# Where the block scales of a quantized attention are applied: fewer spreads on TensorE, products on GpSimd, plain fp32 expert downs

## The chip, the cores and the metric

One Trainium2 chip, all 8 of its cores, one batch row per core; the cores do not talk to each other. The metric is device time of the slowest core in microseconds (us), lower is better. TensorE (PE) multiplies matrices into PSUM, VectorE (DVE) and ScalarE (ACT) read and write PSUM and SBUF, GpSimd (POOL) works on SBUF, SyncE (SP) issues every transfer here.

## The reference

One decoder layer on x of 128 x 256 per core, all in fp32:

```python
x = x + attn(layernorm(x))       # 16 heads of 128; Wq, Wk, Wv, Wo = codes * repeat(scales, 32, axis=0)
x = x + wkv(decay, first, k=layernorm(x), v=ctx)       # a scan over the 128 positions
x = x + ffn(layernorm(x))        # one shared and 7 routed experts, top 3, silu(x W1) * (x Wg) @ W2
```

The four attention weights come as codes and as one scale for each block of 32 rows and each column, so every weight element needs one product with its scale before it is used. Experts have no scales.

## The kernel before, in words

**Tiling.** Heads are taken in four groups of four (g = 0 to 3). Each group needs four weight chunks of 128 x 1024 fp32 (512 KB): (g,Q), (g,K), (g,V), (g,O), sixteen in all. Twelve more hold the experts: eight `up` chunks (W1 and Wg of one expert) and four `down` chunks (W2 of two experts). SyncE loads them in the order of `LOADS` into fourteen stages `w_st` (L259 to L278); a load waits until its stage's last user is done.

**Scales.** The scale rows, four rows for 128 weight rows, come in two tables (`first_in`, `second_in`). For each chunk TensorE multiplies a 0/1 matrix with the table and so spreads the rows over 128 partitions in two PSUM banks (`spread_scales`, L709); VectorE multiplies the chunk by them in place, 512 columns at a time (`scale`, L491). `row_mul` counts these products and everyone who uses a chunk waits on it (`scaled`).

**Two ways to multiply.** Q, K and O weights go through plain fp32 products, which the trace shows as two passes each (`project_T` L722, `project_out` L765). V and expert weights go through `split_mm` (L686): ScalarE casts a chunk to fp32r (`high_part`, L360), GpSimd subtracts the cast from the original (`low_part`, L292), and three fp32r products replace one fp32 product.

**Order.** Every engine has its instructions in one order written out by hand; semaphores link them. Group g on TensorE: project Q, spread, project K, spread, transpose the probabilities of g-1, project the output of g-2, spread, scores of g, attend of g-1, spread, project V. VectorE for group g: `queries`, scale V, `keys`, scale O of g-1, scale next Q, `softmax_max`, `outputs` of g-1, scale next K, `softmax_norm`. The last group's softmax and outputs run in two halves (`turn`). GpSimd: the low parts of V and of the first five expert chunks, then `rstd_of(1)` (L287), the reciprocal root of the second layernorm's variance, two products for the scan, two low parts, `rstd_of(2)`, the other low parts. `rstd_of(1)` has the key transposes (L837), the scan and all that follows behind it.

**Experts.** TensorE follows `EXPERTS_TENSOR`: U is an up (six products of 512 columns), T transposes h, D is a down (six products of 256 columns). ScalarE casts each transposed h and VectorE subtracts to get its low part (`hT_low`, L659). The kernel warms TensorE with products whose result nobody reads (L777, L773).

Of the kernel before, what the change touches and what calls it, by code (L numbers as in the profile page):

```python
# [36 lines left out]
STAGE = 14  # L37
RING = 12
# [6 lines left out]
HIGH_G2, HIGH_G3, HIGH_KEYS, HIGH_X3 = 3, 5, 8, 11  # L45
LOW_V3, LOW_X2, LOW_Y = 2, 5, 7


HIGHS = (0, 1, 2, *(NG + l for l in range(HIGH_G2)), 3, *(NG + l for l in range(HIGH_G2, NFFN)))
LOWS = (0, 1, 2, *(NG + l for l in range(LOW_V3)), 3, *(NG + l for l in range(LOW_V3, NFFN)))  # L50
# [4 lines left out]
EXPERTS_VECTOR = "h1 L0 h2 h3 L1 L2 h4 L3 h5 L4 h6 h7 L5 L6 L7".split()  # L55
# [33 lines left out]
def decoder_layer(nc, first_in, consts, second_in, ctx_in, weights, out):  # L89
    with ExitStack() as stack:  # L90
# [15 lines left out]
        second = sb("second", [P, HALF + R_ALL])  # L106
        cst = sb("cst", [P, C_ALL])
        x, sc_raw = first[:, 0:D], [first[:, D:], second[:, 0:HALF]]
        row = second[:, HALF:]
# [3 lines left out]
        sc = [sb(f"sc{i}", [P, HALF], F32R) for i in range(2)]  # L113
# [41 lines left out]

        flat_hT = [spread[:, 16 + 8 * i:24 + 8 * i, :].rearrange("p a b -> p (a b)") for i in range(2 * HS)]
        hT = [[tiles(t) for t in flat_hT[2 * i:2 * i + 2]] for i in range(HS)]
# [15 lines left out]
        first_ld, cst_ld, second_ld, ctx_ld = (sem(n) for n in ("first_ld", "cst_ld", "second_ld", "ctx_ld"))  # L173
# [28 lines left out]
        up_psum, th_s, zg_s, h_s, hT_psum, h_hi, h_lo, y2_psum, out_s = (sem(n) for n in (  # L202
            "up_psum", "th_s", "zg_s", "h_s", "hT_psum", "h_hi", "h_lo", "y2_psum", "out_s"))
# [54 lines left out]
        def _(sp):  # L258
# [24 lines left out]
        def _(pool):  # L283
# [5 lines left out]
            def low_part(i):  # L289
                pool.wait_ge(w_hi, HIGHS.index(i) + 1)  # L290
# [6 lines left out]

            pool.memset(ident[:], 0.0).then_inc(pool_cst, 1)
# [53 lines left out]
        def _(act):  # L352
# [49 lines left out]
            for g in range(NG):  # L402
# [7 lines left out]
                if g == 2:  # L410
                    high_parts(0, HIGH_G2)
# [543 lines left out]
```

## Time and profile before

| | |
|---|---|
| median of the runs shown | 89.32 us (89.30 to 89.33) |
| the profiled execution | 88.89 us, span 86.8 us on the slowest core |
| spans and mean granted clock of the cores | 86.1 to 86.8 us, 0.999 to 1.000 |
| busy: PE, DVE, ACT, POOL | 78.7, 57.3, 38.9, 48.3 us |
| share of the last chain: PE, DVE, POOL, ACT | 69%, 17%, 4%, 2% |
| HBM read | 15.64 MB |
| attention, last pass of its last projection begins | 54.5 us |
| second layernorm's rstd | 55.85 us |
| first expert product, end of the last | 64.1 us, 84.2 us |

The span is the time from the first to the last instruction; the profiled execution's own time is 2.1 us more. An engine's busy time is not a bound by itself: the chain says which engine the end waited for, stage by stage.

### The profile page before, as it was taken

What the parts mean: (1) busy time and instruction counts of PE and PEld (TensorE: products, weight loads), DVE (VectorE), ACT (ScalarE), POOL (GpSimd) and SP (SyncE); (2) the same over time, 40 slices, a digit from 0 to 9 for tenths busy, and PEclk for the clock granted to TensorE, in tenths of its full rate; (3) what the DMA queues carried; (4) which work ended last, traced back from release to release, by engine and by line L of the source; (5) the groups of instructions that cost most, each with busy time, mean ns of one, the idle gap of its engine ahead of it and who ended that gap; (6) DMA issues with size and microseconds to landing.
All of it is one profiled execution on the core that took longest, in us unless ns stands there. A gap on an engine that the chain in (4) does not pass through costs nothing.

```text
span 86.8 us, 1435 instructions; the slowest of 8 cores (86.1 to 86.8 us)
## 1 busy us (share of the span) xinstructions
PE 78.7 (91%) x485; PEld 68.2 (79%) x485; DVE 57.3 (66%) x126; ACT 38.9 (45%) x91; POOL 48.3 (56%) x42
## 2 busy tenths in 40 slices
PE   2999986899799999999999999999699899999980
PEld 2997964698598999989999679778388578988970
DVE  2378549589879587795864933539945998637640
ACT  6212104290607234079885749349423742533500
POOL 4049903960460007202999999409969999970000
PEclk9999999999999999999999999999999999999999
DMA  2999989999999999999934999100000000000001
GB/s 31 240 191 327 345 272 349 321 302 354 304 368 378 332 330 340 340 366 330 293 125 104 296 213 313 76 0 0 0 0 0 0 0 0 0 0 0 0 8 60
DMA packets 5046, 15.85 MB, mean 183 GB/s; under 512 B 688, under 2 KB 944, under 8 KB 5040
## 3 DMA queue, kind: packets, MB, share of 16 engines
q1 hardware_dynamic: 5040, 15.77, 57.6%
q8 instruction: 4, 0.07, 0.3%
q14 instruction: 2, 0.02, 0.1%
HBM read 15.64 MB, written 0.13 MB: 182 GB/s over the span
## 4 chain that ended last, share of the span: by engine, by line
PE 69%; DVE 17%; issue 5%; POOL 4%; ACT 2%; DVEq 0%; POOLq 0%; ACTq 0%
PE q_ps L722 8%; PE k_ps L722 8%; PE w_ps L765 7%; PE w_ps L686 6%; PE bc_ps L709 6%; PE bc_ps L777 5%; PE v_ps L686 4%; PE t_ps L755 4%; PE q_ps L686 3%; DVE w_st L491 3%; PE bc_ps L686 3%; POOL w_s0l L292 3%; PE s_ps L739 3%; PE k_ps L686 2%; ACT w_s0h L360 1%
## 5 line engine op out<-in xcount | busy, mean ns | idle before, releaser
L491 DVE TENSOR_TENSOR w_st<-w_st,bc_ps 128x512 f32<-128x512 f32 x26 | 16.6, 680 | 2.3 <-PE bc_ps L709 1.8
L709 PE MATMUL bc_ps<-sc,spread 128*128 128x512 f32 x26 | 9.3, 438 | 0.5 <-DVE w_st L491 0.5
L292 POOL TENSOR_TENSOR w_s2l<-w_st,w_s2h 128x1024 fp32r<-128x1024 f32 x2 | 4.8, 2377 | 7.8 <-ACT w_s2h L360 7.8
L722 PEld LDWEIGHTS q_ps<-xnf,w_st 128*128 128x128 f32 x64 | 7.7, 191 | 0.7 <-issue 0.4
L371 ACT ACTIVATE s_ps<-s_ps,nmx 128x128 f32<-128x128 f32 x14 | 4.7, 338 | 7.1 <-DVE nmx L509 6.2
L765 PE MATMUL w_ps<-w_st,oT 128*128 128x256 f32 x32 | 7.9, 379 | 0.0
L722 PEld LDWEIGHTS k_ps<-xnf,w_st 128*128 128x128 f32 x64 | 7.7, 191 | 0.3
L722 PE MATMUL q_ps<-xnf,w_st 128*128 128x128 f32 x64 | 7.9, 276 | 0.0
L722 PE MATMUL k_ps<-xnf,w_st 128*128 128x128 f32 x64 | 7.8, 275 | 0.0
L292 POOL TENSOR_TENSOR w_s1l<-w_st,w_s1h 128x1024 fp32r<-128x1024 f32 x2 | 4.8, 2378 | 3.8 <-ACT w_s1h L360 3.8
L292 POOL TENSOR_TENSOR w_s0l<-w_st,w_s0h 128x1024 fp32r<-128x1024 f32 x2 | 4.8, 2380 | 3.7 <-ACT w_s0h L360 3.7
L765 PEld LDWEIGHTS w_ps<-w_st,oT 128*128 128x128 f32 x32 | 5.7, 190 | 0.6
L777 PE MATMUL bc_ps<-ident 128*128 128x128 f32 x22 | 4.6, 398 | 1.7 <-POOL ident L302 1.7
L777 PEld LDWEIGHTS bc_ps<-ident 128*128 128x128 f32 x22 | 4.4, 308 | 1.7 <-POOL ident L302 1.7
L773 PE MATMUL bc_ps<-sc,spread 128*128 128x512 f32 x21 | 5.4, 405 | 0.0
L292 POOL TENSOR_TENSOR w_s4l<-w_st,w_s4h 128x1024 fp32r<-128x1024 f32 x1 | 2.4, 2376 | 5.2 <-ACT w_s4h L360 5.2
L287 POOL TENSOR_TENSOR rstd<-veps,mhalf 128x1 f32<-128x1 f32 x3 | 2.2, 723 | 5.0 <-DVE veps L466 5.0
L292 POOL TENSOR_TENSOR w_s3l<-w_st,w_s3h 128x1024 fp32r<-128x1024 f32 x2 | 4.8, 2380 | 0.0
L709 PEld LDWEIGHTS bc_ps<-sc,spread 128*128 128x128 f32 x26 | 4.0, 190 | 0.9 <-issue 0.9
L773 PEld LDWEIGHTS bc_ps<-sc,spread 128*128 128x128 f32 x21 | 3.9, 188 | 0.8
L739 PEld LDWEIGHTS s_ps<-kT,qT 128*128 128x128 f32 x28 | 3.7, 191 | 0.3
L497 DVE SCALAR_TENSOR_TENSOR qT<-q_ps,bq 128x512 f32<-128x512 f32 x4 | 2.7, 687 | 1.9 <-PE q_ps L722 1.9
(261 smaller groups left out, 198.0 us busy)
## 6 DMA issues: line engine op xcount, KB each, us to landing
w_st<-weights SPq DMA_DIRECT2D x26, 512.0 KB, 12.9
w_st<-weights SPq DMA_DIRECT2D x4, 256.0 KB, 6.0
second<-second_in SPq DMA_DIRECT2D x1, 391.0 KB, 10.9
first<-first_in SPq DMA_DIRECT2D x1, 384.0 KB, 3.2
ctxT<-ctx_in SPq DMA_DIRECT2D x1, 128.0 KB, 16.1
out<-first SPq DMA_DIRECT2D x1, 128.0 KB, 1.7
cst<-consts SPq DMA_DIRECT2D x1, 33.0 KB, 6.3
```

The costliest lines, as they stand in the source:

```text
L292: pool.tensor_tensor(lo[:], whole(i)[:], hi[:].bitcast(F32), ALU.subtract).then_inc(w_lo, 1)
L371: a = act.activation(at, at, ACT.Exp, bias=nmx[:, i:i + 1], accum_out=rsum[:, i:i + 1])
L491: dve.tensor_tensor(half, half, spread_banks(c)[k][:], mult).then_inc(row_mul, 1)
L497: dve.scalar_tensor_tensor(qT[:], heads(q_ps[:]), SCALE, bias, mult, add).then_inc(q_done, 1)
L686: mm = pe.matmul(out_, l[a], r[b], start=start and n == i == 0, stop=stop and n == len(passes) - 1 and i == len(pairs) - 1)
L709: pe.matmul(spread_banks(c)[k][:], lhs, sc[c // TABLE][:], start=True, stop=True).then_inc(bc_psum, 1)
L722: mm = pe.matmul(ps[:, i * S:(i + 1) * S], w[:, at:at + DH], xnf[:, kt], start=kt == 0, stop=kt == KT - 1)
L739: mm = pe.matmul(scores_at(g, i), qT[:, i], kT[:, i], start=True, stop=True)
L755: mm = pe.matmul(o[:, i - some.start], v_sb[g % 2][:, i], pT[:, i], start=True, stop=True)
L765: mm = pe.matmul(w_ps[:, 0:D], oT[g % 2][:, i], w[:, at[i]:at[i] + D], start=False, stop=g == NG - 1 and i == GH - 1)
L773: pe.matmul(bc_ps[1][:], lhs, sc[0][:], start=True, stop=True)
L777: pe.matmul(bc_ps[1][:, 0:P], ident[:], ident[:], start=True, stop=True)
```

## The change

Sixteen chunks are scaled in three ways instead of one.

- **Spread, as before:** six chunks (`SPREADS`), those of groups 0 and 1 without O. One table is left. The spread for (1,V) moves ahead to group 0.
- **Repeated in memory:** for six chunks of `POOLED`, the host stores each scale 32 times, as a chunk of its own (index `OVER + m`), loaded like a weight. GpSimd multiplies (`multiply`).
- **Shuffled:** for four chunks (`SHUFFLES`) eight scale rows lie in each block of 32 partitions, and VectorE copies one of them to all 32. For (3,K) and (1,O) it writes SBUF and GpSimd multiplies; for (2,V) and (3,V) it writes PSUM and VectorE multiplies (`values`).

So GpSimd takes eight products in. The downs lose their high and low parts and become plain fp32 products straight from the stages, two per expert; only the eight ups are split. O of group 0 is projected after the attend of group 1. Stages grow to 17, the ring of parts shrinks to 9. The tables' second part becomes two loads (`rows`, `shuf_in`), the context is loaded after (3,V) instead of (2,V).

```diff
+OVER = 4
+LOADS = [(0, Q), (0, K), (0, V), (1, Q), (1, K), (1, V), (2, Q), (2, OVER + Q), (2, K), (2, OVER + K), (2, V), (0, O),
+         (0, OVER + O), (3, Q), (3, OVER + Q), (3, K), (1, O), (3, V), (2, O), (2, OVER + O), (3, O), (3, OVER + O)]
+SPREADS = [(0, Q), (0, K), (0, V), (1, Q), (1, K), (1, V)]
+SHUFFLES = [(3, K), (1, O), (2, V), (3, V)]
+POOLED = [(2, Q), (2, K), (0, O), (3, Q), (3, K), (1, O), (2, O), (3, O)]
-STAGE = 14
-RING = 12
+STAGE = 17
+RING = 9
-HIGH_G2, HIGH_G3, HIGH_KEYS, HIGH_X3 = 3, 5, 8, 11
-LOW_V3, LOW_X2, LOW_Y = 2, 5, 7
+HIGH_G3, HIGH_KEYS, HIGH_X3 = 2, 4, 7
+LOW_X2, LOW_Y = 3, 5
...
@@ scaled @@
-            eng.wait_ge(row_mul, 2 * (load_of(g, m) + 1))
+            if (g, m) in POOLED:
+                eng.wait_ge(pool_mul, POOLED.index((g, m)) + 1)
+            else:
+                eng.wait_ge(row_mul, 2 * ([*SPREADS, *SHUFFLES[2:]].index((g, m)) + 1))
...
@@ SyncE @@
                 if i == load_of(1, K):
-                    sp.dma_start(second[:], second_in).then_inc(second_ld, 16)
-                elif i == load_of(2, V):
+                    sp.dma_start(row[:], rows).then_inc(row_ld, 16)
+                elif i == load_of(1, V):
+                    sp.wait_ge(rows_clear, 1)
+                    for b in range(P // BLK):
+                        sp.dma_start(shuf_rows[b * BLK:b * BLK + 2 * len(SHUFFLES)], shuf_in[b]).then_inc(shuf_ld, 16)
+                elif i == load_of(3, V):
                     sp.dma_start(ctxT[:], ctx_in).then_inc(ctx_ld, 16)
...
@@ GpSimd @@
+            def multiply(g, m):
+                c = load_of(g, m)
+                loaded(pool, c)
+                if (g, m) in SHUFFLES:
+                    n = SHUFFLES.index((g, m))
+                    pool.wait_ge(shuffled, 2 * (n + 1))
+                    by = shuf[n]
+                else:
+                    loaded(pool, load_of(g, OVER + m))
+                    by = stage(load_of(g, OVER + m))
+                pool.tensor_tensor(stage(c)[:], stage(c)[:], by[:], ALU.mult).then_inc(pool_mul, 1)
...
             pool.memset(tri[:], 1.0).then_inc(pool_cst, 1)
+            pool.memset(shuf_rows[:], 0.0).then_inc(rows_clear, 1)
...
             low_part(1)
+            multiply(2, Q)
+            multiply(2, K)
+            multiply(0, O)
             low_part(2)
-            low_parts(0, LOW_V3)
+            multiply(3, Q)
+            multiply(3, K)
+            multiply(1, O)
             low_part(3)
-            low_parts(LOW_V3, LOW_X2)
+            multiply(2, O)
+            multiply(3, O)
+            low_parts(0, LOW_X2)
             rstd_of(1)
...
@@ ScalarE @@
             for g in range(NG):
                 if g:
                     high_part(g)
                     copy_pT(g - 1)
-                if g == NG - 1:
-                    high_parts(HIGH_G2, HIGH_G3)
                 softmax_exp(g)
                 copy_v(g)
-                if g == 2:
-                    high_parts(0, HIGH_G2)
             copy_pT(NG - 1)
+            high_parts(0, HIGH_G3)
             copy_pT(NG)
             high_parts(HIGH_G3, HIGH_KEYS)
...
@@ VectorE @@
+            def shuffle(g, m):
+                n = SHUFFLES.index((g, m))
+                dve.wait_ge(shuf_ld, 16 * (P // BLK))
+                for k in range(2):
+                    dve.stream_shuffle(shuf[n][:, k * HALF:(k + 1) * HALF], shuf_rows[:],
+                                       [2 * n + k] * BLK).then_inc(shuffled, 1)
+
+            def values(g):
+                c, n = load_of(g, V), SHUFFLES.index((g, V))
+                dve.wait_ge(shuf_ld, 16 * (P // BLK))
+                for k in range(2):
+                    dve.stream_shuffle(bc_ps[k][:], shuf_rows[:], [2 * n + k] * BLK).then_inc(shuf_bank, 1)
+                loaded(dve, c)
+                for k in range(2):
+                    dve.wait_ge(shuf_bank, 2 * (g - 2) + k + 1)
+                    half = stage(c)[:, k * HALF:(k + 1) * HALF]
+                    dve.tensor_tensor(half, half, bc_ps[k][:], mult).then_inc(row_mul, 1)
...
             for g in range(NG):
                 queries(g)
-                if g:
-                    scale(g, V)
                 keys(g)
-                if g:
-                    scale(g - 1, O)
-                if g < NG - 1:
-                    scale(g + 1, Q)
+                if g == 0:
+                    scale(1, Q)
+                elif g == 3:
+                    values(3)
                 softmax_max(g)
                 if g:
                     outputs(g - 1)
-                if g < NG - 1:
-                    scale(g + 1, K)
-                else:
-                    scale(g, O)
+                if g == 0:
+                    scale(1, K)
+                elif g == 1:
+                    values(2)
+                elif g == 2:
+                    shuffle(3, K)
                 softmax_norm(g)
+                if g == 0:
+                    scale(1, V)
+                elif g == 2:
+                    shuffle(1, O)
...
-            for step in EXPERTS_VECTOR:
-                {"h": gated, "L": hT_low}[step[0]](int(step[1]))
+            for e in range(1, EXP):
+                gated(e)
...
@@ TensorE @@
                 project_T(g, K, k_ps, k_psum, k_done)
-                if g:
-                    spread_scales(g - 1, O)
+                if g == 0:
+                    spread_scales(1, Q)
+                    spread_scales(1, K)
+                    project_v(0, lambda n: n == 1 and scores(0))
+                    spread_scales(1, V)
+                    continue
...
+                probs_T(g - 1)
+                if g == 3:
+                    project_out(1)
+                scores(g)
+                attend(g - 1)
+                if g == 2:
+                    project_out(0)
                 project_v(g)
...
             def down(e):
...
+                loaded(pe, FFN + down_load(e))
+                pe.wait_ge(h_cp, e + 1)
+                w = stage(FFN + down_load(e))
+                for kt in range(KT):
+                    at = e % 2 * HALF + kt * D
+                    mm = pe.matmul(w_ps[:, 0:D], hT[e % HS][:, kt], w[:, at:at + D], start=e == kt == 0,
+                                   stop=e == EXP - 1 and kt == KT - 1)
+                mm.then_inc(y2_psum, 1)
```

## Rows read from the trace of the kernel before

**Rows 1.** the page: TensorE's granted clock in 40 slices; shares of the chain by engine

```profile
PEclk9999999999999999999999999999999999999999
...
PE 69%; DVE 17%; issue 5%; POOL 4%; ACT 2%; DVEq 0%; POOLq 0%; ACTq 0%
```

**Rows 2.** chain of waits in order of time: start us, us, what

```profile
19.47 0.46 PE bc_ps L709 x2
...
30.37 1.78 PE k_ps L722 x16
...
33.11 1.73 PE w_ps L765 x8
...
41.19 1.78 PE k_ps L722 x16
...
52.74 2.17 PE w_ps L765 x10
...
55.85 0.58 POOL rstd L287
...
71.61 0.51 PE w_ps L686 x2
...
73.95 0.72 PE w_ps L686 x6
```

**Rows 3.** timeline of POOL: start us, us, instruction, idle time before it and releaser

```profile
0.79 0.20 POOL L298 MEMSET ident<- 128x128 f32 x1 [0.29 <-POOLq L948]
...
4.93 1.05 POOL L287 TENSOR_TENSOR rstd<-veps,mhalf 128x1 f32<-128x1 f32 x1 [3.04 <-DVE veps L466]
...
22.81 2.37 POOL L292 TENSOR_TENSOR w_s1l<-w_st,w_s1h 128x1024 fp32r<-128x1024 f32 x1 [3.80 <-ACT w_s1h L360]
...
40.58 2.38 POOL L292 TENSOR_TENSOR w_s4l<-w_st,w_s4h 128x1024 fp32r<-128x1024 f32 x1 [5.24 <-ACT w_s4h L360]
...
52.26 2.37 POOL L292 TENSOR_TENSOR w_s8l<-w_st,w_s8h 128x1024 fp32r<-128x1024 f32 x1
```

**Rows 4.** timeline of DVE

```profile
4.88 0.69 DVE L479 TENSOR_TENSOR sc<-first,sc 64x512 fp32r<-64x512 f32 x1
...
12.07 0.69 DVE L491 TENSOR_TENSOR w_st<-w_st,v_ps 128x512 f32<-128x512 f32 x1 [2.25 <-DMA w_st<-weights]
...
19.10 0.69 DVE L525 TENSOR_TENSOR probs<-s_ps,rinv 128x512 f32<-128x512 f32 x1
...
20.31 1.27 DVE L491 TENSOR_TENSOR w_st<-w_st,bc_ps 128x512 f32<-128x512 f32 x2
...
37.12 0.69 DVE L534 TENSOR_TENSOR oT<-t_ps,cst 128x512 f32<-128x512 f32 x1
...
43.01 0.69 DVE L503 TENSOR_TENSOR kT<-k_ps,cst 128x512 f32<-128x512 f32 x1 [0.37 <-PE k_ps L722]
...
70.75 0.48 DVE L654 SCALAR_TENSOR_TENSOR h<-th,we,k_ps 128x256 f32<-128x256 f32 x1
```

**Rows 5.** groups by line and shape: busy us, mean ns | idle before

```profile
L509 DVE TENSOR_REDUCE nmx<-s_ps 128x4 f32<-128x512 f32 x3 | 2.1, 685 | 0.9 <-PE s_ps L739 0.9
...
L328 POOL TENSOR_TENSOR first<-first,second 128x256 f32<-128x256 f32 x1 | 0.7, 737 | 0.0
```

**Rows 6.** timeline of ACT

```profile
21.61 1.05 ACT L360 CAST w_s1h<-w_st 128x1024 fp32r<-128x1024 f32 x1 [2.28 <-DVE w_st L491]
```

**Rows 7.** weight load L272 alone, stretch 10 to 10.5 us, with landing

```profile
L272 SPq DMA_DIRECT2D w_st<-weights x1: 560/560/560, 10.3 to 10.3; - x1
...
DMA to landing us min/median/max: 16.7/16.7/16.7
```

**Rows 8.** timeline of PE

```profile
58.21 3.23 PE L773 MATMUL bc_ps<-sc,spread 128*128 128x512 f32 x13
...
70.88 0.39 PE L686 MATMUL w_ps<-w_s8h,spread 128*128 128x256 f32 x2
```

**Rows 9.** tile bc_ps, 1 to 7 us: duration ns min/median/max

```profile
L777 PE MATMUL bc_ps<-ident x22: 274/421/581, 1.7 to 6.0; 128*128 128x128 f32 x22
```

More of the change, by code:

```diff
@@ L105, in decoder_layer @@
         first = sb("first", [P, D + HALF])
-        second = sb("second", [P, HALF + R_ALL])
+        row = sb("row", [P, R_ALL])
+        shuf_rows = sb("shuf_rows", [P, HALF])
+        shuf = [sb(f"shuf{i}", [P, CHUNK]) for i in range(2)]
         cst = sb("cst", [P, C_ALL])
-        x, sc_raw = first[:, 0:D], [first[:, D:], second[:, 0:HALF]]
-        row = second[:, HALF:]
+        x, sc_raw = first[:, 0:D], first[:, D:]
         ctxT = sb("ctxT", [P, KT, S])
@@ L112, in decoder_layer @@
         spread = sb("spread", [P, P // 2, BLK], F32R)
-        sc = [sb(f"sc{i}", [P, HALF], F32R) for i in range(2)]
+        sc = sb("sc", [P, HALF], F32R)
         w_st = [sb(f"w_st{i}", [P, CHUNK]) for i in range(STAGE)]
@@ L154, in decoder_layer @@
         h = [sb(f"h{i}", [P, D]) for i in range(HS)]
-        flat_hT = [spread[:, 16 + 8 * i:24 + 8 * i, :].rearrange("p a b -> p (a b)") for i in range(2 * HS)]
-        hT = [[tiles(t) for t in flat_hT[2 * i:2 * i + 2]] for i in range(HS)]
+        hT = [oT[0][:, 0:KT], oT[0][:, KT:GH], oT[1][:, 0:KT]]
         bc_ps = [bank(f"bc_ps{i}") for i in range(2)]
@@ L227, in scaled @@
         def scaled(eng, g, m):
-            eng.wait_ge(row_mul, 2 * (load_of(g, m) + 1))
+            if (g, m) in POOLED:
+                eng.wait_ge(pool_mul, POOLED.index((g, m)) + 1)
+            else:
+                eng.wait_ge(row_mul, 2 * ([*SPREADS, *SHUFFLES[2:]].index((g, m)) + 1))
         def whole(i):
-            return stage(load_of(i, V) if i < NG else FFN + i - NG)
+            return stage(load_of(i, V) if i < NG else FFN + UP_AT[i - NG])
         def scores_at(g, i):
@@ L389, in _ @@
             act.wait_ge(first_ld, 16)
-            act.copy(sc[0][:], sc_raw[0][:]).then_inc(sc_hi, 1)
+            act.copy(sc[:], sc_raw).then_inc(sc_hi, 1)
             act.wait_ge(xnT_psum, 1)
@@ L399, in _ @@
             high_part(0)
-            act.wait_ge(second_ld, 16)
-            act.copy(sc[1][:], sc_raw[1][:]).then_inc(sc_hi, 1)
             for g in range(NG):
@@ L772, in keep_warm @@
                 for _ in range(n):
-                    pe.matmul(bc_ps[1][:], lhs, sc[0][:], start=True, stop=True)
+                    pe.matmul(bc_ps[1][:], lhs, sc[:], start=True, stop=True)
             pe.wait_ge(pool_cst, 4)
@@ L801, in _ @@
                     pe.matmul(w_ps[:, 0:D], ident[:], x[:], start=True, stop=False)
-                if g:
-                    probs_T(g - 1)
-                if g > 1:
-                    project_out(g - 2)
-                if g < NG - 1:
-                    spread_scales(g + 1, Q)
-                if g:
-                    scores(g)
-                    attend(g - 1)
-                else:
-                    spread_scales(g + 1, K)
-                    project_v(g, lambda n: n == 1 and scores(g))
-                    continue
-                if g < NG - 1:
-                    spread_scales(g + 1, K)
-                else:
-                    spread_scales(g, O)
+                probs_T(g - 1)
[5 more added lines that the diff above has]
+                    project_out(0)
                 project_v(g)
@@ L919 @@
     loads = (q, k, v, o)
+    repeated = [np.repeat(a[f"L0_attn_w{c}_scales"], BLK, 0) for c in "qkvo"]
+    loads += (*(by_group(s) for s in repeated[:3]), by_head(repeated[3]))
     att = [loads[m][g] for g, m in LOADS]
@@ L930 @@
         NG, SCALE_ROWS, HALF))
-    scales = np.stack([rows_of[m][g] for g, m in LOADS]).reshape(2, P // 2, HALF)
+    scales = np.stack([rows_of[m][g] for g, m in SPREADS]).reshape(-1, HALF)
+    scales = np.concatenate([scales, np.ones((P // 2 - len(scales), HALF), scales.dtype)])
+    shuf = np.stack([rows_of[m][g] for g, m in SHUFFLES]).reshape(2 * len(SHUFFLES), P // BLK, HALF)
+    shuf = shuf.transpose(1, 0, 2)
     cols = [a[f"L0_attn_b{c}"].reshape(NH, DH).T for c in "qkv"]
@@ L935 @@
     cols += [a["L0_ffn_gate_w"].reshape(KT, P, NE).transpose(1, 0, 2).reshape(P, KT * NE)]
-    scales = np.concatenate([scales, scales], 1)
+    scales = np.concatenate([scales, scales])
     rows = np.concatenate([a["L0_attn_bo"], a["L0_ffn_gate_b"], a["L0_ffn_biases"]])
@@ L939 @@
         "consts": np.concatenate(cols, 1),
-        "second_in": np.concatenate([scales[1], np.tile(rows, (P, 1))], 1),
+        "rows": np.tile(rows, (P, 1)),
+        "shuf_in": shuf,
         "weights": np.concatenate([att, ffn]),
```

101 lines of the change are left out of this document (40 added, 61 removed).

## The prediction

> **What bounds the kernel now.** I read the page's shares first: TensorE carries 69% of the chain that ended last [rows 1], so in the attention stage its time is the kernel's until something else is made late. The chain in order of time shows what it does there: the fp32 projections of one chunk (1.78 us), spread pairs (0.46), an output projection (1.73) [rows 2]. GpSimd's timeline shows the slack that the change spends: value parts and expert parts come one at a time, after waits of 3.80 and 5.24 us in the rows shown. The row to keep in view is the rstd of the second layernorm at 55.85: in GpSimd's queue it stands behind the last low part before it (52.26, 2.37 long, so done at 54.63) [rows 2, 3]. GpSimd is in time by 1.2 us now.
>
> **What is removed.** Ten of sixteen chunks lose their spread pair on TensorE, 10 x 0.46 = 4.6 us, and their two products on VectorE, 1.27 a chunk [rows 2, 4]. That becomes time only where what replaces it is not late.
>
> **What GpSimd gets.** Eight products of 128 x 1024 fp32. No row shows one. The nearest are the low parts, same engine, width and number of inputs: 2.37 us, and 2.34 from start to start when nothing waits ((52.26 - 40.58)/5) [rows 3]. Those write fp32r, these fp32; an fp32 addition of 256 columns takes 0.737 [rows 5], hence (2.37 - 0.737)/768 = 2.1 ns a column, which leaves a fixed 0.2: the same line. I take 2.34; ends: 1.27, VectorE's time for these columns [rows 4], and 2.4.
>
> **GpSimd's queue up to the last keys.** The low part of (1,V) opens it. The products of (1,V) now follow the probabilities of group 0 (19.10, 0.69 long): 19.7 to 21.0, where they stood at 20.31 to 21.58. The cast came 0.03 and GpSimd 1.23 after their end [rows 3, 4, 6], so GpSimd starts at 22.2 instead of 22.81. Behind it: (2,Q), (2,K), (0,O), the low part of (2,V), (3,Q), (3,K). The seventh ends at 22.2 + 6 x 2.34 + 2.37 = 38.6. TensorE arrives at (3,K) about then: (2,K) is scaled at 22.2 + 2 x 2.34 + 2.37 = 29.2, and from there to the next key projection took 41.19 - 30.37 = 10.8 us, of which four spread pairs (1.8) go [rows 2]: 38.2. So these keys are projected from 38.6 to 40.4, still 2.6 us ahead of before. VectorE's new work fits under this: the two (3,K) shuffles follow the outputs of group 1, which came at 37.12, 5.0 after the keys' end (30.37 + 1.78); without the output projection moved behind them and two pairs, 2.7 is left [rows 2, 4]. (2,K) is projected at 31.0, so shuffles from about 34.3 to 35.5, wanted at 36.2: the narrowest cover here, 0.7.
>
> **Where it turns.** (3,V) is scaled on VectorE behind the addition of the last keys; before, ahead of it. Keys at 40.45, the next instruction 0.6 later, two shuffles, two products of together 1.27. A shuffle has no row; by VectorE's other passes over 512 columns (685 ns, 0.6 from start to start) I take 0.6; ends 0.48 (256 columns) and 1.27 (two passes) [rows 4, 5], the 512-column row being the nearest. Scaled at 43.5; cast and hand-over 1.23 as above: GpSimd starts that low part at 44.75, idle since (1,O) ended at 41. Queued behind this wait: (2,O), (3,O), three expert low parts, and then the rstd. Six steps: 44.75 + 5 x 2.34 + 2.37 = 58.8; rstd 0.58, ready at 59.4 against 56.43 [rows 2]. **Term one: +2.95 us.** Also behind (3,V): on ScalarE the copy of group 2's probabilities and the exponentials of group 3, on VectorE the maxima. They delay TensorE, whose last projections wait for (2,O) and (3,O) too; I put its last pass near 55.5 (54.91 before: 52.74 + 2.17 [rows 2]). GpSimd is busy until 58.8, so this costs nothing; without that cover it is 0.6.
>
> **Edits at nothing, with their cover.** Moving O of group 0, and two expert casts (about 2 us of ScalarE) between the copies of the two last halves of probabilities: the same 3.3 us from 55.5 to 58.8. Memory: 3.1 MB of repeated scales more, 0.2 less of the rest. Chunk 2 landed at 12.07, chunk 10 at 10.3 + 16.7 = 27.0 [rows 4, 7]: with 0.52 MB of other transfers between, 1.66 us a chunk. (0,O)'s repeated scales are chunk 12 now and land at 29.3, when GpSimd turns to them (22.2 + 3 x 2.34 = 29.2); chunk 7 lands at 21.0 for 24.5, chunk 9 at 24.3 for 26.9, chunk 14 at 32.6 for 33.9, chunk 15 at 34.3 for 36.2; (2,V), chunk 10, at 26.0, so scaled and cast by 28.5 for a low part due at 31.6. A few tenths may be lost. The context, now behind (3,V), lands near 38, long before the second layernorm. On SP each stage is released before its load's turn. The memset of 512 columns ahead of the identity takes under 4 x 0.20 us [rows 3]; VectorE waits 2.25 for chunk 2 until 12.07 [rows 4], which absorbs it.
>
> **The experts.** An output projection makes four products of 256 columns in 1.73, 0.43 each [rows 2]; a down has two: 0.87 against 0.72 for six fp32r passes [rows 2]. Seven downs: +1.05. The first one began at 70.88 and waited for VectorE's low part; its last passes, from 71.61, ended at 72.12 [rows 2, 8]. Now 70.88 to 71.75, and h1 is ready at 71.23 [rows 4]: -0.4. TensorE is in the chain from there on, so VectorE's and GpSimd's savings buy nothing. **Term two: +0.65.**
>
> **Sum.** +3.6 on the profiled execution's 88.89: 92.5. The median of the runs shown, 89.32, is 0.43 above that execution, so I name **92.9 us**.
>
> **A rule weighed.** GpSimd's first rstd took 1.05 us, from 4.93, while VectorE subtracted one SBUF tensor from another until 5.57; the second took 0.58 [rows 2, 3, 4]. So the two can stand in each other's way. The Trainium skill (SBUF — State Buffer, section "SBUF: two separate sides") puts GpSimd and VectorE's two-port modes or two-SBUF-input operations on one exclusively locked pair of ports; VectorE: DVE Perf Modes ("The perf-mode tier table") gives the shuffle a 1x program only. By these, shuffles run free and the sum stands; with a lock it would be rival 3's.
>
> **Rivals.** (1) *GpSimd's fp32 product is shorter than its difference into fp32r*; no row shows it at this width, the 256-column row speaks against it. Of the products up to (3,O) only four decide, since TensorE's 9.0 us between two key projections are a floor: (2,Q), (2,K), (2,O), (3,O). The loss falls under 1.8 us when each takes 2.34 - 1.8/4 = 1.9; at 1.27 they give back 4.3 and TensorE paces the rest: 89, not slower. (2) *TensorE loses its clock.* My schedule leaves it idle for about 1.8 us before the attend of group 2 (scores near 43.5, probabilities copied near 45.3), as long before (2,O) (value product near 47.7, (2,O) scaled at 49.5), and 2.2 before the key transposes. The granted clock is at 9 in all slices [rows 1], yet the first 22 passes, at the cold start, last 421 ns at the median and 274 at the least [rows 9]; what such an idle stretch does later on, no row tells. The 13 warming products after the key transposes (3.23 us [rows 8]) at half rate would end 2 to 3 us later, and y's products stand behind them: 95. The Trainium skill (TensorE: Matmul & The Clock Gate, Part 1) has an idle engine fall to 1.2 GHz; that is this mechanism. (3) *Shuffles and GpSimd block each other:* four shuffles up to (3,K), 0.6 each, push GpSimd by 2.4, or wait for its products: 95.3. (4) *The change does less than it says:* (3,V) is ready early. Then GpSimd runs its fourteen steps from 22.2 without the gap, to 55.0; rstd ready 55.6, 0.85 earlier than now; with the downs 89.1.
>
> **Chances and range.** Forecast 0.72; rival 1 0.08 (0.02 of it faster); rival 2 0.07; rival 3 0.05; rival 4 0.03; anything else 0.05 (0.02 faster, 0.02 within, 0.01 slower). A difference of 2% (1.8 us) is about what a measurement of this kernel can tell from no change. Faster: 0.04. Within 2%: 0.06 + 0.03 + 0.02 = 0.11. Slower: 0.85. The forecast's own range: products 0.3 shorter, -1.2; shuffles of 1.27, +1.3; with a few tenths of memory 91.5 to 94.5. To hold 8 in 10 it reaches to rival 2 and towards rival 1: 90.9 to 95.2.
>
> **What would show it.** Right: GpSimd without a gap from 22.2 to 41, a gap of 3 to 4 us ended by (3,V)'s cast, products of 2.3 to 2.4, rstd 3 us later, the last stretch 0.6 longer. Wrong: GpSimd waiting ahead of the rstd, as now; products well under 2.3; or (3,V) cast before 43.

## The result, and the profile after

The changed kernel took **94.14 us** at the median (11 runs, 93.05 to 97.52) against 89.32 for the kernel before (10 runs). The ratio is 1.049, with a 95% interval of 1.045 to 1.053, so it is slower by about 4.4 us; this ratio and all comparisons below leave out runs in which cores ran disturbed at a lower clock (with them, 94.14 / 89.32 is 1.054; without them the changed kernel took 93.05 to 94.14), and of e3's profiled execution the two cores, 0 and 1, to which that happened. The forecast was 92.9 us, slower: the sign held, and so did the mechanism of the larger term, but the size came out 1.2 us short of the median. The profiled execution took 93.59 us with a span of 91.9 on core 0 (before 88.89 and 86.8), so the profile has 5.1 us of span to explain, where the sum made 3.6.

The page of the changed kernel: busy times of PE and GpSimd, TensorE's granted clock in 40 slices, bytes read, shares of the chain that ended last.

```profile
PE 77.6 (84%) x449; PEld 66.0 (72%) x449; DVE 50.2 (55%) x118; ACT 34.2 (37%) x86; POOL 56.7 (62%) x46
...
PEclk9999999999999999999999999965999999999998
...
HBM read 18.59 MB, written 0.13 MB: 204 GB/s over the span
...
PE 29%; POOL 21%; DMA 18%; issue 12%; SPq 12%; DVE 3%; ACT 1%; POOLq 0%; ACTq 0%
```

Against [rows 1] TensorE's share of the chain fell from 69% to 29% and GpSimd's rose from 4% to 21%: the bound moved to the engine that took the products in. Another 30% are loads and their issue (DMA 18%, SPq 12%): on this core the chain passes through a wait for the repeated scales of (0,O), and all of it before 29.72 us is the way to their landing. The clock row shows a dip (6, 5) that was not there before.

GpSimd's timeline on core 0, from the low part of (1,V) to the rstd, with start, duration and, in brackets, the idle time before an instruction and what ended it; L322 is the product, L306 a low part.

```profile
22.17 2.36 POOL L306 TENSOR_TENSOR w_s1l<-w_st,w_s1h 128x1024 fp32r<-128x1024 f32 x1 [4.55 <-ACT w_s1h L389]
24.48 4.72 POOL L322 TENSOR_TENSOR w_st<-w_st 128x1024 f32<-128x1024 f32 x2
29.72 2.36 POOL L322 TENSOR_TENSOR w_st<-w_st 128x1024 f32<-128x1024 f32 x1 [0.52 <-DMA w_st<-weights]
...
34.34 2.38 POOL L322 TENSOR_TENSOR w_st<-w_st 128x1024 f32<-128x1024 f32 x1
36.68 4.70 POOL L322 TENSOR_TENSOR w_st<-w_st,shuf 128x1024 f32<-128x1024 f32 x2
45.46 2.37 POOL L306 TENSOR_TENSOR w_s3l<-w_st,w_s3h 128x1024 fp32r<-128x1024 f32 x1 [4.08 <-ACT w_s3h L389]
47.78 4.67 POOL L322 TENSOR_TENSOR w_st<-w_st 128x1024 f32<-128x1024 f32 x2
52.60 2.36 POOL L306 TENSOR_TENSOR w_s4l<-w_st,w_s4h 128x1024 fp32r<-128x1024 f32 x1 [0.15 <-ACT w_s4h L389]
...
59.59 0.57 POOL L301 TENSOR_TENSOR rstd<-veps,mhalf 128x1 f32<-128x1 f32 x1
```

This is the first term. A product lasts 2.36 to 2.38 and the next one starts 2.34 behind it, as was taken. The queue runs almost without a stop from 22.17 to 41.38, then stands idle for 4.08 us until (3,V)'s cast, and then has six pieces to do before the rstd, which starts at 59.59 with nothing idle before it. In [rows 3] the same queue had waited 3.80 and 5.24 for casts, and in the kernel before it also waited ahead of the rstd:

```profile
55.85 0.57 POOL L287 TENSOR_TENSOR rstd<-veps,mhalf 128x1 f32<-128x1 f32 x1 [1.23 <-DVE veps L466]
```

VectorE on the same core, around the last keys and around the rstd:

```profile
34.81 0.74 DVE L521 STREAM_SHUFFLE shuf<-shuf_rows 128x512 f32<-128x512 f32 x1
...
41.21 0.69 DVE L546 TENSOR_TENSOR kT<-k_ps,cst 128x512 f32<-128x512 f32 x1 [1.42 <-PE k_ps L761]
41.82 0.01 DVE L529 LOAD_MASK_SELECT bc_ps<-shuf_rows  x1
41.82 0.69 DVE L529 STREAM_SHUFFLE bc_ps<-shuf_rows 128x512 f32<-128x512 f32 x1
...
43.03 1.27 DVE L534 TENSOR_TENSOR w_st<-w_st,bc_ps 128x512 f32<-128x512 f32 x2
...
57.39 0.15 DVE L490 TENSOR_SCALAR veps<-mv 128x1 f32<-128x1 f32 x1
...
60.19 0.28 DVE L624 TENSOR_SCALAR lnx<-ident,rstd 128x128 f32<-128x128 f32 x1 [2.25 <-POOL rstd L301]
```

The rows from 41.21 to 43.03 are the way that puts (3,V) late (the first row, a shuffle for (3,K), is read further down): keys out of PSUM, two shuffles (the second starts at 42.43), two products, and only then ScalarE's cast (44.34). The last two show the cost: the rstd's input (`veps`) starts at 57.39 and the rstd could have started 0.2 later, but VectorE waited 2.25 for it.

### The profile page after: what moved, and what is told of

The parts are those of the page before. It is cut to its first block, busy times and chain, and to the rows that moved or that the text cites. A ratio compares the mean times of both kernels' runs of the same rounds, so it can differ in the third digit from the quotient of the medians.

```text
span 91.9 us, 1351 instructions; the slowest of 8 cores (90.7 to 91.9 us)
## 1 busy us (share of the span) xinstructions
PE 77.6 (84%) x449; PEld 66.0 (72%) x449; DVE 50.2 (55%) x118; ACT 34.2 (37%) x86; POOL 56.7 (62%) x46
## 3 DMA queue, kind: packets, MB, share of 16 engines
HBM read 18.59 MB, written 0.13 MB: 204 GB/s over the span
## 4 chain that ended last, share of the span: by engine, by line
PE 29%; POOL 21%; DMA 18%; issue 12%; SPq 12%; DVE 3%; ACT 1%; POOLq 0%; ACTq 0%
DMA w_st<-weights 18%; POOL w_st L322 12%; PE w_ps L923 8%; SPq L282 6%; PE bc_ps L728 5%; PE bc_ps L812 4%; PE q_ps L728 3%; POOL w_s4l L306 3%; POOL w_s5l L306 3%; POOL w_s6l L306 3%; SPq L288 2%; SPq L265 2%; PE k_ps L728 2%; PE k_ps L867 1%; ACT w_s4h L389 1%
## 5 line engine op out<-in xcount | busy, mean ns | idle before, releaser
L322 POOL TENSOR_TENSOR w_st<-w_st 128x1024 f32<-128x1024 f32 x6 | 14.1, 2370 | 0.5 <-DMA w_st<-weights 0.5
L804 PE MATMUL w_ps<-w_st,oT 128*128 128x256 f32 x32 | 8.0, 384 | 1.7 <-POOL w_st L322 1.7
L923 PE MATMUL w_ps<-w_st,oT 128*128 128x256 f32 x32 | 7.9, 379 | 0.0
L306 POOL TENSOR_TENSOR w_s1l<-w_st,w_s1h 128x1024 fp32r<-128x1024 f32 x2 | 4.8, 2376 | 4.5 <-ACT w_s1h L389 4.5
L804 PEld LDWEIGHTS w_ps<-w_st,oT 128*128 128x128 f32 x32 | 5.6, 190 | 2.7 <-issue 2.1
L306 POOL TENSOR_TENSOR w_s0l<-w_st,w_s0h 128x1024 fp32r<-128x1024 f32 x2 | 4.8, 2380 | 3.3 <-ACT w_s0h L389 3.3
L923 PEld LDWEIGHTS w_ps<-w_st,oT 128*128 128x128 f32 x32 | 5.8, 190 | 0.7
L794 PE MATMUL t_ps<-pT,v 128*128 128x128 f32 x28 | 4.0, 282 | 2.3 <-ACT pT L413 2.3
L812 PE MATMUL bc_ps<-sc,spread 128*128 128x512 f32 x21 | 5.8, 425 | 0.0
L794 PEld LDWEIGHTS t_ps<-pT,v 128*128 128x128 f32 x28 | 3.4, 191 | 2.9 <-ACT pT L413 2.9
L306 POOL TENSOR_TENSOR w_s3l<-w_st,w_s3h 128x1024 fp32r<-128x1024 f32 x1 | 2.4, 2367 | 4.1 <-ACT w_s3h L389 4.1
L812 PEld LDWEIGHTS bc_ps<-sc,spread 128*128 128x128 f32 x21 | 4.2, 208 | 0.8
L306 POOL TENSOR_TENSOR w_s2l<-w_st,w_s2h 128x1024 fp32r<-128x1024 f32 x2 | 4.8, 2382 | 0.0
L322 POOL TENSOR_TENSOR w_st<-w_st,shuf 128x1024 f32<-128x1024 f32 x2 | 4.7, 2378 | 0.0
```

Source lines behind the costliest of these rows:

```text
L306: pool.tensor_tensor(lo[:], whole(i)[:], hi[:].bitcast(F32), ALU.subtract).then_inc(w_lo, 1)
L322: pool.tensor_tensor(stage(c)[:], stage(c)[:], by[:], ALU.mult).then_inc(pool_mul, 1)
L794: mm = pe.matmul(o[:, i - some.start], v_sb[g % 2][:, i], pT[:, i], start=True, stop=True)
L804: mm = pe.matmul(w_ps[:, 0:D], oT[g % 2][:, i], w[:, at[i]:at[i] + D], start=False, stop=g == NG - 1 and i == GH - 1)
L812: pe.matmul(bc_ps[1][:], lhs, sc[:], start=True, stop=True)
L923: mm = pe.matmul(w_ps[:, 0:D], hT[e % HS][:, kt], w[:, at:at + D], start=e == kt == 0, stop=e == EXP - 1 and kt == KT - 1)
```

## The experiments

Each kernel is the changed one with the edit shown, unless another base is named. Beside the time I use three numbers from the profiles: when the rstd starts (mean of the eight cores), the time from the rstd's start to the first expert product (U0), on the core where it is longest, and from there to the start of the last addition.

```
run                           ratio to before          rstd, mean   rstd to U0, most   U0 to end
before                        1                        55.45        8.29               20.07 to 20.11
after                         1.049 [1.045, 1.053]     59.25        8.82               20.90 to 20.95
e1 rstd sooner                1.035 [1.026, 1.044]     57.57        8.29               20.90 to 20.95
e2 (3,V) early                1.008 [1.005, 1.012]     55.70        8.67               20.90 to 20.94
e3 downs alone                1.008 [1.003, 1.012]     55.71        8.29               20.91 to 20.94
e4 keep warm                  1.048 [1.041, 1.056]     59.29        9.00               20.91 to 20.95
e5 half products              1.017 [1.012, 1.022]     56.71        8.82               20.90 to 20.94
e6 = e2 + e1                  0.987 [0.983, 0.992]     54.29        8.29               20.90 to 20.95
e7 = e6 + order               0.985 [0.981, 0.990]     53.20        9.31               20.92 to 20.95
e8 = e7 + casts later         0.976 [0.971, 0.981]     53.17        8.29               20.90 to 20.95
e10 = e8 + (2,Q) first        0.970 [0.967, 0.974]     52.41        8.30               20.91 to 20.94
```

**e1: one expert low part less before the rstd.**

```diff
-LOW_X2, LOW_Y = 3, 5
+LOW_X2, LOW_Y = 2, 4
```

> The changed kernel with one expert low part moved from ahead of the second layernorm's rstd in GpSimd's queue to behind it (two ahead instead of three). Nothing is left out. Theory (the rstd is late because of what stands ahead of it on GpSimd): the rstd starts when its input is there, near 57.5 us instead of 59.6, TensorE's idle stretch ahead of the key transposes goes, 2.1 to 2.6 us less than the changed kernel, ratio to the kernel before 1.02 to 1.03. Rival (the 3 MB of added loads, or TensorE's clock, slow everything): no more than 0.5 us less, ratio 1.04 to 1.05.

Measured: 1.035 [1.026, 1.044]. The rstd now waits for its input instead of the other way round; GpSimd's row on core 2:

```profile
58.53 0.57 POOL L301 TENSOR_TENSOR rstd<-veps,mhalf 128x1 f32<-128x1 f32 x1 [0.33 <-DVE veps L490]
```

The mean start comes 1.7 us sooner and no further, because the attention itself ends late. So of the 3.8 us by which the rstd slipped, about half is GpSimd's queue behind the attention, and taking that away uncovers a late attention underneath. The time gave back 1.2 us, less than the 2.1 that were expected; the interval leaves both 1.03 and 1.04 open, so the start times decide. A part of the lateness is TensorE's clock: on cores 3, 4 and 5 it fell behind the wait for (2,O), where passes took 1.06 instead of 0.60, and their last pass came 0.3 to 0.7 later for it, 0.2 on the mean of the eight.

**e2: (3,V) scaled early.** Its two shuffles and products go behind those of (1,O), ahead of the last queries and keys.

```diff
 elif g == 2:
     shuffle(1, O)
+    values(3)
...
-elif g == 3:
-    values(3)
```

> The changed kernel with the scaling of (3,V) on VectorE moved from behind the addition of the keys of group 3 to the end of group 2. Theory (GpSimd's gap of 4 us ahead of (3,V)'s low part is caused by the place of that scaling): the gap falls to about 0.5 us, (2,O), (3,O), the three expert low parts and the rstd all come 3.5 us sooner; 3 to 4 us less than the changed kernel, ratio to the kernel before 1.00 to 1.015. Rival (GpSimd's length alone decides, the gap is filled by something else; or TensorE then waits): under 1 us less, ratio over 1.035.

Measured: 1.008. GpSimd on core 4:

```profile
42.00 2.35 POOL L306 TENSOR_TENSOR w_s3l<-w_st,w_s3h 128x1024 fp32r<-128x1024 f32 x1 [0.77 <-ACT w_s3h L389]
...
56.13 0.58 POOL L301 TENSOR_TENSOR rstd<-veps,mhalf 128x1 f32<-128x1 f32 x1
```

The gap shrinks from 4.08 to 0.77 and the mean rstd comes back from 59.25 to 55.70, within 0.25 of the kernel before. One place in VectorE's order was worth 3.6 us of the 4.4. The rstd still stands 2.2 behind its input.

**e3: the plain fp32 downs alone**, put into the kernel before; the high and low parts of the down weights are still made, but not read, and h's low part is left out, as in the change.

```diff
 def down(e):
-    split_mm(...)
+    mm = pe.matmul(w_ps[:, 0:D], hT[e % HS][:, kt], w[:, at:at + D], ...)
```

> The kernel before with only the downs changed to plain fp32 products straight from the stages (their high and low parts are still made, by ScalarE and GpSimd, but not used). Theory: the last stretch, from the first expert product to the end, is 0.65 to 0.85 us longer, ratio to the kernel before 1.006 to 1.010. Rival (the wait for VectorE's low part that goes is worth more than the longer passes): ratio 0.995 to 1.000.

Measured: 1.008, 0.7 us, and U0 to the end 20.91 to 20.94 instead of 20.07 to 20.11. What e2 gives back and what e3 costs make together the whole difference.

**e4: ten more products that keep TensorE busy while it waits for the rstd.**

```diff
-WARM_START, WARM_X1, WARM_X2, WARM_KEYS = 11, 2, 8, 13
+WARM_START, WARM_X1, WARM_X2, WARM_KEYS = 11, 2, 18, 13
```

> The changed kernel with 18 instead of 8 warming products between the last output projection and the key transposes, ten more of 0.23 us, which fill TensorE's idle stretch of 2.1 us there. Theory (after that idle stretch TensorE ran at a lower clock, which cost 0.5 us between the rstd and the first expert product): the key transposes take 0.7 us again instead of 1.2, granted clock 1.00 there, 0.4 to 0.6 us less than the changed kernel, ratio to the kernel before 1.040 to 1.046. Rival (the slower passes have another cause, or the lost time is hidden behind the scan): the same ratio as the changed kernel, 1.049.

Measured: 1.048, no change that can be measured. The key transposes on core 0 and on core 4:

```profile
59.51 0.68 PE L867 MATMUL k_ps<-lnx,probs 128*128 128x128 f32 x4
```

```profile
61.01 0.61 PE L867 MATMUL k_ps<-lnx,probs 128*128 128x128 f32 x4
```

All eight cores ran these four passes at full speed, where in the changed kernel three of the eight had not; in e2 and e5, which keep the idle stretch, the clock fell there on three and on four. So the slow passes go with the idle stretch before them. On core 4 the attention ended late, as its clock had fallen earlier, behind (2,O); there the extra products overran the rstd (59.19) and the transposes began 1.82 after it instead of 1.04, so that the cure cost more than the illness (9.00 from rstd to U0 against 8.82). The slowest core was another, core 5, where GpSimd waited 1.16 for the scales of (0,O). The time did not show the 0.5 us that a profile row gives to the clock; its interval is too wide to rule it out.

**e5: GpSimd multiplies 512 of each 1024 columns**; the other half stays unscaled.

```diff
-pool.tensor_tensor(stage(c)[:], stage(c)[:], by[:], ALU.mult).then_inc(pool_mul, 1)
+pool.tensor_tensor(stage(c)[:, 0:HALF], stage(c)[:, 0:HALF], by[:, 0:HALF], ALU.mult).then_inc(pool_mul, 1)
```

> The changed kernel with GpSimd's eight scale products made over 512 of each chunk's 1024 columns, so that each costs what VectorE takes for a whole chunk (about 1.27 us instead of 2.37); the other 512 columns of these eight chunks stay unscaled. Theory (the prediction's first rival as costed: only four of the seven products up to (3,O) decide, because TensorE's work between the two last key projections is a floor): the rstd comes 4.3 to 4.8 us sooner, ratio to the kernel before 0.99 to 1.005. Rival (all seven products lie on the path): 7.5 us sooner, ratio 0.955 to 0.97. Rival (the products' length matters little): ratio over 1.03.

Measured: 1.017, outside every expectation: halving all eight products (2.36 to 1.27) gave back 2.9 us. GpSimd on core 2, then a shuffle and three projections there:

```profile
29.96 1.26 POOL L322 TENSOR_TENSOR w_st<-w_st 128x512 f32<-128x512 f32 x1 [1.93 <-DMA w_st<-weights]
...
35.71 1.29 POOL L322 TENSOR_TENSOR w_st<-w_st,shuf 128x512 f32<-128x512 f32 x1 [0.95 <-DVE shuf L521]
...
44.51 2.37 POOL L306 TENSOR_TENSOR w_s3l<-w_st,w_s3h 128x1024 fp32r<-128x1024 f32 x1 [5.46 <-ACT w_s3h L389]
...
50.58 2.36 POOL L306 TENSOR_TENSOR w_s4l<-w_st,w_s4h 128x1024 fp32r<-128x1024 f32 x1 [1.24 <-ACT w_s4h L389]
```

```profile
34.82 0.74 DVE L521 STREAM_SHUFFLE shuf<-shuf_rows 128x512 f32<-128x512 f32 x1
```

```profile
26.85 2.04 PE L761 MATMUL q_ps<-xnf,w_st 128*128 128x128 f32 x16
28.73 1.95 PE L761 MATMUL k_ps<-xnf,w_st 128*128 128x128 f32 x16
...
38.27 1.95 PE L761 MATMUL k_ps<-xnf,w_st 128*128 128x128 f32 x16
```

The time saved in products turned into waits: 1.93 for the scales of (0,O), 0.95 for a shuffle, 5.46 instead of 4.08 for (3,V), 1.24 instead of 0.15 for an expert cast. The projections show why less came back than expected: none of them waits for GpSimd any more, so TensorE's own work, 9.54 from (2,K) to (3,K), sets when the last keys come. Cheap products alone don't repair the order.

**e6: e2 and e1 together** (in e2 the rstd still stood 2.2 us behind its input).

> (3,V) scaled at the end of group 2 and two expert low parts ahead of the rstd instead of three, both in the changed kernel; nothing is left out. Theory (both waits are GpSimd's queue and add up as far as the variance is ready): (3,V) early alone left the rstd 2.2 us behind its input; now it starts with its input, 1.8 to 2.2 us sooner than there, ratio to the kernel before 0.98 to 0.99, faster than before. Rival (the early part of the attention, or the context's products, take the place): ratio 1.00 or more.

Measured: 0.987, as expected; each edit frees what the other one covered.

**e7: e6 with one more low part behind the rstd, (2,V)'s low part ahead of the product of (0,O), and the copies of the last two halves of probabilities ahead of the expert casts.**

```diff
-LOW_X2, LOW_Y = 2, 4
+LOW_X2, LOW_Y = 1, 3
 multiply(2, K)
-multiply(0, O)
 low_part(2)
+multiply(0, O)
...
 copy_pT(NG - 1)
-high_parts(0, HIGH_G3)
 copy_pT(NG)
-high_parts(HIGH_G3, HIGH_KEYS)
+high_parts(0, HIGH_KEYS)
```

> Four moves in the changed kernel, nothing left out: (3,V) scaled at the end of group 2; one expert low part ahead of the second layernorm's rstd instead of three; GpSimd takes the low part of (2,V) before the product of (0,O), whose scales landed 0.5 us late; ScalarE copies both halves of the last probabilities before it casts expert chunks. Theory (the change's saving on TensorE is real and was lost only to the order of the queues): attention ends near 51.5 us, rstd near 52.5, 3.5 us ahead of the kernel before, 0.85 given back by the downs: ratio 0.965 to 0.975. Rival (memory's added 3 MB or the expert low parts, now later, give it back): ratio 0.985 to 1.01.

Measured: 0.985; the rival's number. The rstd did come 1.1 us sooner, but the way from it to the first expert product grew to 9.31 on core 2, 8.88 on core 6 and 8.43 on core 5. ScalarE on core 2 shows what stands in it:

```profile
60.77 1.05 ACT L389 CAST w_s1h<-w_st 128x1024 fp32r<-128x1024 f32 x1 [2.42 <-DMA w_st<-weights]
61.72 0.37 ACT L455 CAST xnTh<-w_ps 128x256 fp32r<-128x256 f32 x1
```

The cast of an expert chunk waits 2.42 for its load, and the cast of the transposed x3, which the first expert product needs, is queued behind it.

**e8: e7 with that chunk's cast behind the x3 cast.**

```diff
-HIGH_G3, HIGH_KEYS, HIGH_X3 = 2, 4, 7
+HIGH_G3, HIGH_KEYS, HIGH_X3 = 2, 4, 6
```

> The kernel of e7 with the casts of the late-landing expert chunk moved behind the copy of the transposed x3 on ScalarE (HIGH_G3, HIGH_KEYS, HIGH_X3 = 2, 4, 6). Theory: in e7 ScalarE stood 0.95 us at a cast whose chunk landed at 59.8 us, ahead of the copy that the first expert product needs; with the cast behind that copy, the time from the rstd's end side to the first expert product is again 8.28 us on all cores (e7: up to 9.31), and the late cores gain 0.3 to 1.0 us: 87.3 to 88.0 us, ratio 0.975 to 0.983. Rival: the memory sets the pace anyway, since the expert stage then waits for the same chunk one step later: ratio 0.983 to 0.990, as e7.

Measured: 0.976, as expected: 8.28 to 8.29 on all cores, with the rstd where it was. ScalarE on core 4 now reaches the x3 cast before its input:

```profile
61.93 0.37 ACT L455 CAST xnTh<-w_ps 128x256 fp32r<-128x256 f32 x1 [2.92 <-PE w_ps L879]
```

So memory did not pace e7; one instruction in the wrong place in ScalarE's queue did.

**e9 and e10: e8 with the product of (2,Q) ahead of the low part of (1,V).**

```diff
+multiply(2, Q)
 low_part(1)
-multiply(2, Q)
```

> The kernel of e8 with GpSimd's product of (2,Q) put ahead of the low part of (1,V), into the stretch in which GpSimd stood idle. Theory: the products bound the way to the last group's keys, so that a start of 1 to 2 us sooner brings the projections of Q2 and K2 sooner by their waits in e7 (0.9 and 0.3 us): 0.5 to 1.2 us less than e8, ratio 0.963 to 0.975. Rival: the repeated scales and the chunk of (2,Q) land only at 20 to 22 us, and the low part of (1,V) behind it comes later by as much as the product came sooner: the time of e8 within 0.3 us, or above it.

> The kernel of e9 once more, with more rounds, since only two undisturbed runs of it were left and no interval. Theory (the product of (2,Q) in GpSimd's idle stretch brings the last keys sooner): 0.3 to 0.8 us less than the kernel of e8, ratio to before 0.966 to 0.974. Rival (the low part of (1,V) comes later by as much): ratio 0.974 to 0.981, as e8.

e9 gave 86.64 and 87.05 us, too few for an interval; e10, the same kernel, gave 86.87 us, 0.970 [0.967, 0.974], 2.6 us less than before. GpSimd on core 0 of e10:

```profile
22.15 2.35 POOL L322 TENSOR_TENSOR w_st<-w_st 128x1024 f32<-128x1024 f32 x1 [4.38 <-DMA w_st<-weights]
...
41.78 2.35 POOL L306 TENSOR_TENSOR w_s3l<-w_st,w_s3h 128x1024 fp32r<-128x1024 f32 x1 [0.77 <-ACT w_s3h L389]
...
52.98 0.57 POOL L301 TENSOR_TENSOR rstd<-veps,mhalf 128x1 f32<-128x1 f32 x1 [0.64 <-DVE veps L489]
```

On this core the load lands too late (22.15) for much gain, as the rival had it; on core 4 the product began at 20.92. The mean rstd is 0.76 sooner than in e8. The number is the theory's, the way is not. The last keys, through which e9's theory had it come, are projected only 0.27 sooner on the mean, but the low part of (3,V) starts 0.89 sooner. The keys of group 2 come 0.93 sooner, and in VectorE's order the shuffles and products of (3,V) stand behind them; that this is the cause is read from the order and not tested. GpSimd waits 0.64 ahead of the rstd; in the kernel before it had waited 1.23.

## Why the prediction came out as it did

**The turn: right in mechanism.** (1,V)'s low part was put at 22.2 (22.17), GpSimd's gap at 3 to 4 us (4.08), its end at (3,V)'s cast (so), six pieces of 2.34 to 2.37 behind it (so). e2 shows the cause by itself: with (3,V) early the rstd is within 0.25 of the kernel before. One sum ahead of it does not come out: 5.0 less an output projection (1.73) and two pairs (0.92) is 2.3, not 2.7. It did no harm: the shuffles of (3,K) started at 34.81 (34.3 forecast) and were there when GpSimd turned to (3,K).

**Term one: +2.95 forecast, +3.73 measured on core 0** (rstd done at 60.16 against 56.43). Four steps were mis-sized. The timeline of TensorE on core 0:

```profile
29.25 2.05 PE L761 MATMUL k_ps<-xnf,w_st 128*128 128x128 f32 x16 [0.28 <-POOL w_st L322]
...
32.14 1.13 PE L778 MATMUL s_ps<-kT,qT 128*128 128x128 f32 x8 [0.39 <-issue]
...
37.11 1.95 PE L761 MATMUL q_ps<-xnf,w_st 128*128 128x128 f32 x16
39.12 2.05 PE L761 MATMUL k_ps<-xnf,w_st 128*128 128x128 f32 x16
...
45.92 1.16 PE L794 MATMUL t_ps<-pT,v 128*128 128x128 f32 x8 [1.54 <-ACT pT L413]
...
50.28 0.67 PE L804 MATMUL w_ps<-w_st,oT 128*128 128x256 f32 x2 [1.68 <-POOL w_st L322]
...
53.80 0.71 PE L794 MATMUL t_ps<-pT,v 128*128 128x128 f32 x4 [0.72 <-ACT pT L413]
...
60.62 1.19 PE L867 MATMUL k_ps<-lnx,probs 128*128 128x128 f32 x4 [2.10 <-DVE lnx L624]
```

- *TensorE's way to the last keys.* The prediction took 9.0 from the keys of group 2 to those of group 3 and had GpSimd set their start, at 38.6. On cores 2 to 6 the last keys waited for nothing from GpSimd, and the way took 9.65. 0.39 of it stands ahead of the scores of group 2, which no longer have an output projection between the keys and themselves and start when VectorE is done with the keys (31.34, 0.69 long): moving O of group 0 was put at nothing and, by these rows, cost this; no run moved it back. At that pace the keys start at 38.9 on core 0, 0.3 late.
- *Memory for (0,O).* Its repeated scales were put at 29.3, "when GpSimd turns to them"; GpSimd waited 0.52 here, till 29.72 (1.12 on core 1, nothing on cores 3 to 6). The prediction named "a few tenths" for the range and put none in the sum. The last keys came at 39.12, so 0.2 of the wait was left.
- *The keys' projection.* 1.78 came from the chain, which counts passes from the end of those before them. On the timeline such a group lasts 1.95 in a stream (37.11) and 2.05 behind a wait (29.25), and from the first pass of the last keys to VectorE's addition it was 2.09, where the sum had 1.85: 0.2.
- *The cast of the first expert chunk*, 0.15 late at 52.60. The shuffles (0.61 from start to start) and the products were as taken; roundings take back 0.1.

**TensorE's last pass: "near 55.5", measured 56.7 on this core** and 56.0 to 57.4 on all. It still hid behind GpSimd, as the prediction said, but the price without that cover was named as 0.6 and is more: in e1, without it, the rstd stood 2.1 us behind before's on the mean (57.57 against 55.45). Three waits stand in the way, rows above: 1.54 for the probabilities of group 2, 1.68 for (2,O), and 0.72 for a copy of probabilities behind two expert casts, the edit "at nothing" that e7 undid. The kernel before has none of the three.

**Term two: +0.65 forecast, +0.84 measured** (20.94 against 20.10 on core 0; 0.80 to 0.88 by core in e3). The seven downs are right. The chain of the changed kernel, start and duration:

```profile
75.29 0.86 PE w_ps L923 x4
...
86.69 2.61 PE w_ps L923 x12
```

A down is 0.86, against 0.72 in [rows 2]. What failed is the first one's gain, -0.4: it took the start 70.88 from the timeline [rows 8], where a pass begins before the one ahead of it has ended (that one lasts from 70.42 to 71.04), and added the chain's 0.87 to it. On the chain's scale the down ends at 76.15, 7.78 after the first expert product, against 72.12 - 64.14 = 7.98 before: -0.2.

**Rival 2, the clock: given 0.07 as something that replaces the forecast; it came beside it, small.** The three idle stretches came as it named them: 1.54 before the attend of group 2 (1.8), 1.68 before (2,O) (1.8) and 2.10 before the key transposes (2.2). Behind the last of them, on core 0, the four passes took 1.19 instead of 0.68. Busy times in a stretch, with granted clock, DMA share and GB/s in the last three columns, for core 0 and then core 2:

```profile
core 0: us, PE busy (x) PEld busy (x) DVE busy (x) ACT busy (x) POOL busy (x), PEclk, DMA share, GB/s
...
60.50:63.00 2.50, 2.38 (x9) 2.23 (x10) 0.70 (x2) 1.15 (x6) 0.38 (x1) 0.51 0.15 62
63.00:66.00 3.00, 3.00 (x14) 2.51 (x14) 2.93 (x7) 2.88 (x4) 3.00 (x3) 0.84 0.00 0
```

```profile
60.50:63.00 2.50, 2.50 (x16) 2.14 (x15) 1.53 (x3) 2.32 (x7) 1.55 (x3) 1.00 0.10 43
```

Core 0 ran at 0.51, the lower level of 1.2 GHz, and was back within the warming products; core 2 had the same 2.10 us of idle time and kept its clock. Cores 0, 3 and 4 lost 0.4 to 0.5 us from rstd to first expert product, the others nothing: the rival's 2 to 3 us was far too much, since only the ten passes and the first warming ones ran slow. The clock fell at the rival's second place too, on cores 1 and 3. Core 1:

```profile
52.14 1.06 PE L794 MATMUL q_ps<-pT,v 128*128 128x128 f32 x4
52.99 1.06 PE L804 MATMUL w_ps<-w_st,oT 128*128 128x256 f32 x2
```

On core 0 these took 0.61 and 0.60. Core 1's last pass came 0.7 later for it, and GpSimd's queue hid that; in e1, where the queue is shorter, it showed. The Trainium skill (TensorE: Matmul & The Clock Gate, Part 1) has an idle engine fall to 1.2 GHz, and core 0 agrees; why core 2 did not fall, no run here tells.

On core 0 the three add up: 3.73 + 0.50 + 0.84 = 5.07 of 5.1 us of span. The median lies in the forecast's own range, 91.5 to 94.5, but by luck in part: its upper end was priced for shuffles of 1.27, which did not come, and was filled by TensorE's longer way, memory and the clock instead.

**Rival 1, cheap products:** they cost 2.36 each, so it fell; but its price was wrong as well. It had 4.3 us given back at 1.27 each, and e5 measured 2.9. Of the 2.1 of (2,Q) and (2,K) 1.5 came, counted from the start of (1,V)'s low part to (2,K)'s projection (7.08 here, 5.55 in e5), as TensorE then had no wait left there; of the 2.1 of (2,O) and (3,O) 1.1, as GpSimd then waited 1.24 for the expert cast. That TensorE's work between two key projections is a floor was right, its size (9.0) was not: 9.54 in e5.

**Rival 3, a lock between shuffles and GpSimd: fell.** The shuffle at 34.81 runs inside GpSimd's product of (3,Q) (34.34 to 36.72): 0.74 us writing SBUF beside 0.69 writing PSUM, and that product took 2.38 like the others. In e5 a shuffle of this pair ran while GpSimd stood idle (34.82, row above; GpSimd's next product starts at 35.71) and took 0.74 as well, so the longer time is not GpSimd's doing. The Trainium skill's 1x entry for the shuffle (VectorE: DVE Perf Modes, "The perf-mode tier table") and the lock rule of SBUF — State Buffer ("SBUF: two separate sides"), by which such an instruction leaves GpSimd alone, agree with this.

**Rival 4** is what e2 makes by hand: the forecast for it was 89.1 (rstd 0.85 sooner than before); e2 gave 1.008, about 90, with the rstd 0.25 later, since the gap did not vanish (0.77 on core 4, and 0.21 for a shuffle and 0.16 for a cast besides).

## What to carry to other kernels

Work that moves to an engine with slack also moves to that engine's order: before adding to its queue, look for the one small instruction that everything later waits for (here the rstd of 0.57 us) and count what stands ahead of it, and then for the longest wait in the middle of that queue and what it is waiting for. Here one edit in another engine's order (e2) gave back 3.6 us, more than halving the added work did (2.9), and with the queues put in order the same change beats the kernel it slowed down (0.970). The kernel before was not put in order in the same way, so this does not compare the two at their best. When adding up steps, take all times from one scale: the timeline's starts overlap (a key projection lasts 1.95 there), the chain's do not (1.78), and a group of passes behind a wait has no overlap with those before it (2.05).

## What the hardware showed that was not expected

- A shuffle of 512 fp32 columns into PSUM costs the same step as any other pass of VectorE at that width (0.61 from start to start, 0.69 long), one into SBUF a little more (0.64 and 0.74 in the pair at 34.81), and loading its pattern 0.01.
- The same idle stretch of 2.10 us before the same passes left the clock at 1.00 on core 2 and at 0.51 on core 0 of one execution, and a stretch of 1.67 was followed by the lower level on two cores of eight.
- 2.95 MB more from memory (18.59 against 15.64) made GpSimd wait at one place in the changed kernel, for nothing to 1.12 us by core. The wait grew where GpSimd came there sooner: 1.93 in e5 on core 2, and 4.38 on core 0 for the product that e10 brings forward. In e7 a cast that waited 2.42 for a load held up urgent work queued behind it, and in e8 no longer.
